# A transformer layer on 8 cores: windows of 512 queries outermost, other matmuls laid between attention steps by a timetable

## The edit

The same computation in another order. The unit of the loop is now a window of 512 queries: for each batch entry 4 windows, in each the 8 pairs of heads, in each pair 16 steps of 128 keys (NG = 1024 steps in all; in the last window a step has 256 keys by 256 queries). K (all pairs), V (all pairs) and the normalised, turned x stay in SBUF for a whole batch entry; Q has a ring of ten units. All other matmuls are groups (K, Q, V: projections; A: turning the attention output; Y: output matmul; X, L: turning the second and the next batch entry's first layer norm; F: feed-forward) that a timetable, worked out when the kernel is built, lays between the steps; Y, X and F of a window are laid in the next window. The groups use two PSUM banks in turn. V is made in 512 columns. The attention output passes through HBM in bf16, and so does the second entry's normalised x. Weights come turned from the host and are cast to bf16 by GpSimd's DMA. All layer norms are made by VectorE with bn_stats, and their inverse roots by GpSimd; ScalarE does nothing but exponentials after the first tiles.

```diff
-NQW = 4
-KCN = 16
-NU = NFC * NQW
+NW = 4
+NUN = NB * NW * NFC
+NST = 16
+NG = NUN * NST
+NGL = NG - NFC * NST
+QR = 10
+NVH = 10
...
-def prep_of(b, n):
...
+class Timetable:
+    def window(self, b, w):
+        wi = b * NW + w
+        s0 = wi * NFC * NST
+        y = [[("Y", (wi - 1) * 4 + t, h) for h in range(2)] for t in range(4)]
+        x = [[("X", (wi - 1) * 4 + t, h) for h in range(2)] for t in range(4)]
+        f = [[("F", (wi - 1) * 4 + t, h) for h in range(2)] for t in range(4)]
+        rest, self.rest = self.rest, []
+        if wi and w and wi < NB * NW - 1:
+            self.rest = f.pop()
+        if w == 0:
+            late = [y[0], y[1] + x[0], f[0], y[2] + x[1], f[1], y[3] + x[2], f[2] + x[3],
+                    [("gap", 2)] + f[3]]
+            for fc in range(NFC):
+                g = [("Q", b, 1, 0), *rest] if b and fc == 0 else []
+                if wi == 0 and fc == 0:
+                    g += [("V", 0, 0, tc) for tc in range(NVH, NTC)]
+                if fc < 7:
+                    g += [("K", b, fc + 1, q) for q in range(4)]
+                    g += [("Q", b, 0, fc + 1), ("Q", b, 1, fc + 1)]
+                if 1 <= fc < 4:
+                    g += [("V", b, 1, tc) for tc in range(NTC) if tc * 3 // NTC == fc - 1]
+                if wi:
+                    g += late[fc]
+                lead = 2 if wi == 0 and fc == 0 else 0
+                self.lay(g, s0 + fc * NST + lead, s0 + (fc + 1) * NST - 1)
+        elif w < 3:
+            q = [("Q", b, w + 1, fc) for fc in range(NFC)]
+            self.due += [(s0 + 16 * fc - 15, [q[fc]]) for fc in range(2, NFC)]
+            self.due.sort()
+            self.lay([q[0], q[1], *rest], s0, s0 + 14)
+            gap = ("gap", 2)
+            self.lay([*y[0], *y[1], gap, *x[0], gap, *f[0], *y[2], *x[1], gap, *f[1], *y[3], *x[2],
+                      gap, *f[2], *x[3]], s0 + 15, s0 + 127)
+        elif b + 1 < NB:
+            gap = ("gap", 2)
+            self.lay(rest, s0, s0 + 14)
+            self.lay([*y[0], *y[1], gap, *x[0], gap, *f[0], *y[2], *x[1]], s0 + 15, s0 + 62)
+            v = [("V", b + 1, 0, tc) for tc in range(NTC)]
+            k = [("K", b + 1, 0, q) for q in range(4)]
+            self.lay([*v[0:3], *f[1], *v[3:5], *y[3], *v[5:7], *x[2], *k[0:2], *f[2], *x[3], *v[7:12],
+                      *k[2:4], *v[12:16], ("Q", b + 1, 0, 0)], s0 + 65, s0 + 126)
+        else:
+            gap = ("gap", 2)
+            n = NIT - 4
+            self.lay(rest, s0, s0 + 14)
+            yl, xl, fl = [[[(k, n + i, h) for h in range(2)] for i in range(2)] for k in "YXF"]
+            self.lay([*y[0], *y[1], gap, *x[0], gap, *f[0], *y[2], *x[1], gap, *f[1], *y[3]],
+                     s0 + 15, s0 + 73)
+            self.lay([*x[2], gap, *f[2], *yl[0], *x[3], gap, *f[3], *yl[1], *xl[0], gap,
+                      *fl[0], ("gap", 4), *xl[1], gap, *fl[1]], s0 + 74, s0 + 126)
...
+        def group(g, lo, hi):
+            gi = tt.at[g]
+            ps = psF[gi % 2]
+            if lo == 0 and gi >= 2:
+                e.wait_ge(f_ev, gi - 1)
+            if g[0] == "K":
+                _, b, fc, q = g
+                if lo == 0:
+                    e.wait_ge(m_wk, b * NFC + fc + 1)
+                    if fc == 0:
+                        ln_wait(b, q)
+                for i in range(lo, hi):
+                    dc = fc + i
+                    m = e.matmul(ps[:, :], wkb[fc % 2][:, i * 128:(i + 1) * 128],
+                                 lnxt[:, dc * T + q * 512:dc * T + (q + 1) * 512],
+                                 start=(i == 0), stop=(i == NDC - fc - 1))
...
+            elif g[0] == "V":
+                _, b, p, tc = g
+                if lo == 0:
+                    e.wait_ge(ld_wv, 32 * (b * 2 + p + 1))
+                    if p == 0:
+                        ln_wait(b, tc // 4)
+                for i in range(lo, hi):
+                    m = e.matmul(ps[:, :], lnxt[:, i * T + tc * 128:i * T + (tc + 1) * 128],
+                                 wvb[:, i * 512:(i + 1) * 512], start=(i == 0), stop=(i == NDC - 1))
...
+        first = [g for c in range(4) for g in tt.head[c]]
+        for tc in range(6):
+            turn(tc)
+        for i, g in enumerate(first):
+            group(g, 0, tt.parts(g))
+            if i < NTC - 6:
+                turn(6 + i)
+            if i in (4, 8):
+                s_step(i // 2 - 2)
+                s_step(i // 2 - 1)
+        e.wait_ge(tr_ev, 2 * NTC)
+        def paired(s):
+            return s // (NFC * NST) % NW == 0
+        def fill(s):
+            for g, lo, hi in tt.fill[s]:
+                group(g, lo, hi)
+        for s in range(NG):
+            first_of_unit = 0 < s < NGL and s % NST < 2
+            if paired(s):
+                if s % 2:
+                    continue
+                for k in (s + 2, s + 3):
+                    if k >= 4:
+                        s_step(k)
+                if first_of_unit:
+                    fill(s)
+                    fill(s + 1)
+                av_step(s)
+                av_step(s + 1)
+                if not first_of_unit:
+                    fill(s)
+                    fill(s + 1)
+                continue
+            if s + 2 < NG:
+                s_step(s + 2)
+            if first_of_unit and s % NST == 0:
+                fill(s)
+                continue
+            if first_of_unit:
+                av_step(s - 1)
+            av_step(s)
+            fill(s)
+        for g in tt.tail:
+            group(g, 0, tt.parts(g))
...
+        def exp(s):
+            e.wait_ge(s_mm, s + 1)
+            if s >= 4:
+                e.wait_ge(av_mm, s - 3)
+            e.activation(pt[s % 4][:, :], psS[s % 2][:, :], AF.Exp, scale=SCALE
+                         ).then_inc(p_exp, 1)
+        normalise(0)
+        for tc in range(NTC):
+            if tc + 1 < NTC:
+                normalise(tc + 1)
+            if tc in (11, 12):
+                exp(tc - 11)
+            if tc == 15:
+                exp(2)
+            turned(tc)
+        exp(3)
+        for s in range(4, NG):
+            exp(s)
...
+        def evict(g):
+            gi = tt.at[g]
+            ps = psF[gi % 2]
+            e.wait_ge(f_mm, gi + 1)
+            if g[0] == "K":
+                _, b, fc, q = g
+                if b:
+                    e.wait_ge(s_mm, ((b * NW - 1) * NFC + fc + 1) * NST)
+                op = e.tensor_copy(kfm[:, fc * T + q * 512:fc * T + (q + 1) * 512], ps[:, :])
+            elif g[0] == "Q":
+                _, b, w, fc = g
...
+            elif g[0] == "Y":
+                h = g[2]
+                if g[1] and h == 0:
+                    own.wait()
+                elif h == 0:
+                    e.wait_ge(ln1a, NTC)
+                op = e.tensor_tensor(yt[:, h * 512:(h + 1) * 512], ps[:, :],
+                                     bub[:, h * 512:(h + 1) * 512], ALU.add)
+            else:
+                h = g[2]
+                if g[1] and h == 0:
+                    e.wait_ge(o_rdy, g[1])
+                op = e.tensor_copy(ft[:, h * 512:(h + 1) * 512], ps[:, :])
+            op.then_inc(f_ev, 1)
+        def norm(n):
...
+        own = Chain(e, pool_own)
+        own.tick(e.memset(mhalf[:], -0.5))
+        own.wait()
+        for tc in range(NTC):
+            f = fam1[tc % 2]
+            e.wait_ge(v_rdy, 2 * tc + 2)
+            if tc >= 2:
+                e.wait_ge(ln1a, tc - 1)
+            own.tick(e.tensor_tensor(f["rstd"], f["ve"], mhalf[:], ALU.pow))
+            own.wait()
+            e.tensor_tensor(f["nb"], f["nm"], f["rstd"], ALU.mult).then_inc(ln1_st, 1)
+            if tc in (1, 9):
+                load_wk(0, tc // 8)
+                load_wq(tc // 8)
+            if tc == 3:
...
-    wk = np.ascontiguousarray(np.asarray(L0_attn_Wk, dtype=np.float32))
+    wk = np.asarray(L0_attn_Wk, dtype=np.float32).reshape(8, 128, 8, 128)
+    wk = np.ascontiguousarray(wk.transpose(0, 3, 2, 1)).reshape(D, D)
+    wq = np.asarray(L0_attn_Wq, dtype=np.float32).reshape(8, 128, 8, 128)
+    wq = np.ascontiguousarray(wq.transpose(0, 3, 2, 1)).reshape(D, D)
+    wv = np.asarray(L0_attn_Wv, dtype=np.float32).reshape(2, 512, 8, 128)
+    wv = np.ascontiguousarray(wv.transpose(0, 3, 2, 1)).reshape(256, 4096)
+    wu = np.ascontiguousarray(np.asarray(L0_attn_Wu, dtype=np.float32).T)
...
```

More of the change, by code:

```diff
@@ L61, in build_nc @@
     w_d = {k: nc.dram_tensor(k, [D, D], F32, kind="ExternalInput").ap()
-           for k in ("wk", "wq", "wv", "wu", "wf")}
+           for k in ("wk", "wq", "wu", "wf")}
+    w_d["wv"] = nc.dram_tensor("wv", [256, 4096], F32, kind="ExternalInput").ap()
     bu_d = nc.dram_tensor("bu", [1, D], F32, kind="ExternalInput").ap()
@@ L92, in build_nc @@
[L92 to L95, removed]
-    ob = [sb(f"ob{j}", [128, 512], BF16) for j in range(2)]
[L97 to L100, removed]
+    qf = sb("qf", [128, QR * 512], BF16)
+    wut = sb("wut", [128, NDC * D], BF16)
+    wft = sb("wft", [128, NDC * D], BF16)
```

(165 more changed lines are left out.)

1135 lines of the change are left out of this document (645 added, 490 removed).

## What the kernel has to compute

```python
x = x + _layernorm(attn(_layernorm(x)))       # x is (16, 2048, 1024), float32
x = x + _layernorm(ffn(_layernorm(x)))

# attn: 16 heads of 64
keys = x @ jnp.triu(Wk).T;  queries = x @ jnp.tril(Wq).T;  values = x @ Wv.T
dot = jnp.einsum('bqhs,bkhs->bhqk', queries, keys) * scale
out = jnp.einsum('bhqk,bkhs->bqhs', jax.nn.softmax(dot), values)
return out @ Wu.T + bu
# ffn
return jnp.einsum('bsd,od->bso', x, weight) + pooled @ disha   # pooled: sums of every 64th feature
```

## Where the time went without the edit

| | |
|---|---|
| time, median of 3 | 1861.4 us (1859.76 to 1864.72) |
| the profiled execution | 1860.71 us, span of its slowest core 1859.2 us |
| spans of the 8 cores | 1852.0 to 1859.2 us, granted clock 0.924 to 0.929 |
| PE busy | 1396.8 us (75%), 15248 matmuls |
| ACT busy | 1348.7 us (73%) |
| DVE busy | 682.1 us (37%) |
| POOL busy | 19.8 us (1%) |
| PE busy in 0 to 60 us, 760 to 860 us, 1800 to 1860 us | 13.19, 73.12, 27.14 us |
| moved | 88.24 MB, HBM read 68.78 MB |

### Profiler output for the unedited kernel

How to read it: one execution, slowest core, us unless ns; L and a number is a source line. 1 busy time by engine, 2 the same in 40 slices (tenths; PEclk the granted TensorE clock), 3 DMA queues, 4 the chain that set the end, 5 groups by cost and what they waited for, 6 DMA issues and landing times.

```text
span 1859.2 us, 41797 instructions; the slowest of 8 cores (1852.0 to 1859.2 us)
## 1 busy us (share of the span) xinstructions
PE 1396.8 (75%) x15248; PEld 797.4 (43%) x15248; DVE 682.1 (37%) x1635; ACT 1348.7 (73%) x1747; POOL 19.8 (1%) x36
## 2 busy tenths in 40 slices
PE   1328999999999877767522489999999998777674
PEld 1215555555565542323211255555555555422221
DVE  3552222222222353454555422222222224535544
ACT  3445999999999973555534469999999988655553
POOL 0000000000000000000000000000000000000000
PEclk9999999999999998899755599999999999999886
DMA  5430000000000140222344200000000002302121
GB/s 143 152 115 1 2 2 2 2 2 2 2 2 2 47 143 17 68 79 80 115 133 149 91 2 2 2 2 2 2 2 2 2 2 76 131 1 91 68 91 68
DMA packets 26133, 88.24 MB, mean 47 GB/s; under 512 B 3281, under 2 KB 4817, under 8 KB 25938
## 3 DMA queue, kind: packets, MB, share of 16 engines
q1 hardware_dynamic: 21330, 68.79, 11.9%
q0 software_dynamic: 4608, 16.78, 2.2%
HBM read 68.78 MB, written 16.78 MB: 46 GB/s over the span
## 4 chain that ended last, share of the span: by engine, by line
ACT 40%; PE 23%; issue 18%; DVE 17%; ACTq 1%; DVEq 1%; DMA 0%; SPq 0%; POOL 0%; POOLq 0%
ACT pt L435 31%; PE psM L210 5%; PE psS L238 5%; PE psO L210 3%; PE psO L196 3%; PE psO L259 2%; DVE fa L588 2%; DVE jnk L589 2%; DVE xt L629 2%; ACT yt L463 2%; PE psM L259 2%; DVE wc L517 2%; ACT psO L476 2%; PE psS L371 2%; DVE xt L626 1%
## 5 line engine op out<-in xcount | busy, mean ns | idle before, releaser
L435 ACT ACTIVATE pt<-psS 128x1024 bf16<-128x1024 f32 x1024 | 986.3, 1043 | 129.0 <-PE psS L240 105.5
L238 PE MATMUL psS<-qf,kf 64*128 64x512 bf16 x1024 | 388.8, 380 | 68.5 <-ACT pt L435 66.2
L240 PE MATMUL psS<-qf,kf 64*128 64x512 bf16 x1024 | 395.4, 386 | 0.0
L354 PE MATMUL psS<-slotB,lnxt 128*128 128x512 bf16 x512 | 160.5, 484 | 103.1 <-ACT lnxt L453 103.1
L259 PE MATMUL psO<-vp,pt 128*128 128x65 bf16 x4096 | 212.0, 194 | 10.4 <-ACT pt L435 4.9
L259 PE MATMUL psM<-vp,pt 128*128 128x65 bf16 x4096 | 212.1, 195 | 9.4 <-DVE qf L541 5.8
L259 PEld LDWEIGHTS psO<-vp,pt 128*128 128x128 bf16 x4096 | 168.6, 97 | 89.9 <-issue 66.4
L259 PEld LDWEIGHTS psM<-vp,pt 128*128 128x128 bf16 x4096 | 168.5, 98 | 87.2 <-issue 66.4
L238 PEld LDWEIGHTS psS<-qf,kf 64*128 64x128 bf16 x1024 | 94.6, 93 | 140.0 <-issue 103.6
L371 PE MATMUL psS<-slotA,aofm 128*128 128x512 bf16 x512 | 129.5, 398 | 21.6 <-ACT psS L466 19.3
L354 PEld LDWEIGHTS psS<-slotB,lnxt 128*128 128x128 bf16 x512 | 58.7, 119 | 194.8 <-issue 167.5
(11 more groups left out here) (89 smaller groups left out, 1455.2 us busy)
## 6 DMA issues: line engine op xcount, KB each, us to landing
xt<-x SPq DMA_DIRECT2D x64, 512.0 KB, 4.4
out<-xt POOLq DMA_DIRECT2D x32, 512.0 KB, 3.0
wraw<-wv SPq DMA_DIRECT2D x16, 512.0 KB, 3.6
wraw<-wu SPq DMA_DIRECT2D x16, 512.0 KB, 3.6
wraw<-wf SPq DMA_DIRECT2D x16, 512.0 KB, 3.5
wraw<-wk SPq DMA_DIRECT2D x2, 512.0 KB, 6.0
wraw<-wq SPq DMA_DIRECT2D x2, 512.0 KB, 3.6
wraw<-wk SPq DMA_DIRECT2D x2, 448.0 KB, 4.1
```

The lines of the kernel that those rows point to most:

```text
L238: e.matmul(psS[sp][:, 0:512], kf[par][0:64, kc * 128:(kc + 1) * 128], qf[par][0:64, q0:q0 + 512], start=True, stop=True, tile_position=(0, 0))
L240: e.matmul(psS[sp][:, 512:1024], kf[par][64:128, kc * 128:(kc + 1) * 128], qf[par][64:128, q0:q0 + 512], start=True, stop=True, tile_posit ...
L354: m = e.matmul(psS[1][:, half * 512:(half + 1) * 512], lnxt[:, dc * T + tc * 128:dc * T + (tc + 1) * 128], slot["B"][:, dc * D + half * 51 ...
L435: e.activation(pt[kc % 4][:, :], psS[sp][:, :], AF.Exp, scale=SCALE).then_inc(p_exp, 1)
```

## Measured

Run time went down by 23.4%.

The new kernel takes 1425.69 us (median of 10 runs; 1861.33 us before): a ratio of 0.7664, 95% interval 0.7637 to 0.7691. That is 436 us less than before, and 126 us more than I predicted, outside my range.

What follows compares the result with a forecast made beforehand. The prediction took ScalarE's exponentials (986 us) as the floor; windows priced by TensorE step costs summed to 1154 us, with about 75 ahead and 30 at the end 1260, plus 40 for stalls: 1300 us, range 1235 to 1385.

Steps and rivals of the forecast that it cites:

- My first step: Outside attention: the serial chain over tiles would go nearly all under the attention steps, whose number, 1024, stays.
- The unit costs: Attention steps: a bare step takes about 0.66 us, each 512-column matmul beside it 0.22 us.
- The start: Before the steps: loading and normalising 16 tiles, 8.4 MB of x and first weights at 146 GB/s, about 75 us.
- the first window behind it: First window of the first batch entry: 128 steps with 358 other matmuls, put at 163 us.
- The floor that ScalarE sets: Attention steps: ScalarE's exponentials, busy 986 us together, 0.963 us a step, bound the time from below.
- My reading of where attention stood before: Kernel before: attention covers only about 160 to 640 us and 1040 to 1600 us of the span.
- the 40 us for waits on VectorE: Attention steps: groups of other matmuls wait for VectorE to empty one of two banks, 0.69 us an eviction; 40 us added.
- my rival: Attention: denser work drops TensorE's clock from 1.00 to 0.50; for two thirds of attention, about 2030 us; slower had chance 0.04.
- my sum: Whole kernel: eight windows 1154 us, about 75 ahead and about 30 at the end, giving 1260 us before stalls.
- The end: After the steps: two tiles' layer norms and output matmuls, put at about 30 us.

## Review

### Why the prediction was wrong in size and right in direction

**What made the kernel faster: the overlap, as forecast.** My first step said that the serial chains of layer norms, output and feed-forward matmuls, and the turns, would go under the attention steps. They did: time outside attention fell from 789 to 96 us, while the stretch with attention grew from 1070 to 1329 us. With the work of half of the tiles taken out from under the steps again, as four blocks, the kernel took 1616.4 us against 1425.7, and 71 to 76 us passed in each block from one exponential to the next. So half of the tiles, without cover, cost 191 us; all of them would cost about 380 at the same rate, an estimate. That makes the overlap the main cause of the measured 436 us. The narrower claim that TensorE has less to do was tested on V: with V in 128-column matmuls again the kernel took 1425.8 us, so wide V matmuls give nothing. The rest of what the new kernel saves TensorE and ScalarE (weights turned and cast elsewhere, which had kept TensorE busy for 56.4 us; fewer passes on ScalarE) wasn't run by itself, nor was the shorter start, 49 us for 159.5: how much of the 436 us these hold stays open.

**The unit costs held.** I took 0.66 us for a bare attention step (scores and 65-column matmuls of 128 keys) and 0.22 us for each 512-column matmul beside them. In the new kernel a step with two of them takes 1.11 us, and by the medians over window 4 one with three takes 1.32 and one with four 1.54. The start was put at 75 us and the first window behind it at 163, together 238, and they took 240.6: the steady steps begin at 72.6 us and take 168.0. (The first exponential stands at 49.0 us already; four run while the last tiles are still normalised and projected.) That the start came out at 73 is in part luck, as I had priced its loads at 146 GB/s and they ran at 197 up to 49 us, and TensorE's first projections filled the rest. The floor that ScalarE sets was put at 0.963 us a step, the mean busy time of one; back to back they start every 0.905 us, and no window as a whole is bound by them. My reading of where attention stood before, 160 to 640 and 1040 to 1600 us, was rough: it stood at 160 to 694 and 1081 to 1616, which enters no term of the sum.

**The step that failed: the 40 us for waits on VectorE.** I said that groups of other matmuls would wait for VectorE to empty one of two banks, and added 40 us. The right engine, but mostly another wait, and too small. In the new kernel TensorE stands 92 us for VectorE, all its wait rows added up, and only some 24 of them are waits for a group's bank, the kind that I had named. With VectorE's layer-norm passes cut to 8 columns, and nothing changed for TensorE, the kernel took 1325.9 us and these waits 32: VectorE's layer-norm passes cost 100 us, the end's share (about 11 us) among them. The wait that weighs most is the one between two pairs of heads: the bank that collects the attention output must be divided and freed by VectorE before the next unit's 65-column matmuls start. Before, two such buffers took turns by unit; the new kernel has one for each head. VectorE takes its passes in a fixed order, and with a layer-norm pass of 0.7 to 1.3 us in front the division comes late: 62 waits, 47.5 us, up to 4.2 us each. With the passes merely kept out of two of the last steps ahead of the division, these waits fell to 5.6 us and the kernel took 1373.75 us, 52 less.

**The clock: my rival had the sign of the load wrong.** I named a fall of TensorE's clock under denser work as the way to slower. It did fall to 0.50, but for 92 us between the second window and the last, in pieces of 3.4 to 6.8 us, and behind stops, not under load: after TensorE had stood 2.06 us the same scores took 0.60 us where they had taken 0.39. With fewer stops there was less of it (41 to 61 us over the eight cores with the passes kept out of the two steps, 14 to 24 us with the passes cut to 8 columns) although TensorE was busier, 90% of the span for 88%; with half of the tiles' work in four blocks it was 208 to 229 us. So a wait for VectorE is paid twice, once standing and once at half clock. How much each costs can be estimated from the traces. A step that takes 1.11 us takes 1.95 at half clock, so 0.43 us are lost for each us there. Between the new kernel and the one with passes of 8 columns, TensorE's waits for VectorE fall by 60 us and its time at half clock, over the whole span, by 83 us (134 to 51), which is worth 36: 96 of the 100 us. For the passes kept out of two steps it is 37 us of waits and 38 us at half clock, worth 16: 53 where the kernel became 52 us faster. The Trainium skill, "TensorE: Matmul & The Clock Gate", section "HAM oscillation — how this bites in real kernels", tells of a kernel whose waits for data slow the clock again and again, and reckons the cost as the time at 1.2 GHz times one half. By that rule, as an estimate, 92 us cost at most 46 here, less where ScalarE would have been the slower engine anyway. The trace agrees nearly, with 0.43 where the rule has one half. No run here changes the clock without the waits, so the split stays an estimate.

**Smaller terms.** Without the 40 us my sum was 1260 us, and the kernel took 166 more: 145 in windows 2 to 8, 18 at the end, 3 up to there. The end was put at 30 us and took 47.9. There each tile goes through VectorE and GpSimd one pass after another, and the mean granted clock is 0.72; with the passes cut to 8 columns it took 37.2. And my sum averaged each window: a step with no other matmul can't go below 0.905 us, so it can't lend its slack to one with four at 1.54. Step by step, the unit costs give windows 2 to 8 about 1010 us where I had 991, a miss of some 19 us. The windows measured 1136 us together, and 1047 with the passes cut to 8 columns. The last 37 us, between 1010 and 1047, are about what that run's trace still shows: 16.5 us of waits for the division, 6.0 for a bank that holds the turned second layer norm, 3.7 for the attention output's reload from HBM, and 24 us at half clock, worth some 10; no run took these out one by one.

### What to carry to other kernels

When serial work is laid under a paced loop, price the engine that hands buffers over by the order of its queue and not by its busy share: VectorE was busy 53% and its layer-norm passes still cost 100 us of 1426. Keep it free just ahead of the pass for which the paced engine waits, or keep two buffers there (the kernel before did; it was not tried in the new one). And when a sum of step costs is made, take the larger of the engines for each step, not for the window, and count a stop of TensorE more than once.

### What the runs showed of the hardware

- Stops of TensorE of only 1.4 to 2.1 us in otherwise dense work were followed by 3.4 to 6.8 us at a granted clock of 0.50 in the new kernel; before, in the first entry's attention, the stops on the slowest core were 1.1 us or shorter and the clock stayed at 1.00. Such stops did not always bring it down: 6 of 26 in the new kernel did not, the longest of them 2.45 us, and neither did one of 1.5 and one of 1.7 us on two cores of the kernel before.
- A step of 1.11 us at full clock (scores, eight 65-column and two 512-column matmuls) took 1.95 us at a granted clock of 0.50.
- Four 128-column matmuls against one of 512 columns with the same stationary tile: 130.0 us busy for 2048 against 126.2 us for 512, with their weight loads (120.2 us) hidden beside them, and no difference in the kernel's time.
- Exponentials of 1024 columns last 1.03 us each but start every 0.905 us back to back.
